# Where a router's last steps run in a Mamba stage that carries expert tiles

### What is the reference?

```python
x = x + attention(layernorm(x))                 # 16 heads, causal
x = x + ffn(layernorm(x))
x = x + mamba(layernorm(x))
x = x + ffn(layernorm(x))

# mamba: 16 states for each of 256 channels
h = dA_t * h + dBx_t                            # a scan over the 512 tokens
y_t = einsum("bdn,bn->bd", h, C_t)

# ffn: 8 experts of width 512, the best 2 of each token
logits = x @ router_w
top_vals, top_idx = top_k(logits, 2)
importance = softmax(top_vals)
out = sum over the two of importance * ((silu(x @ w1) * (x @ w3)) @ w2)
```

### Which lines change?

Of the routing of the batch before, three steps move into the next batch: count on PE and place on DVE at its state 0, weigh on DVE at state 1, the ratio on ACT and the scatter on POOL at state 2. Count gets a bank of its own (tile_u in place of pp), so raise of an expert tile waits until the placing that read that bank is done. In the last batch all routing steps run at earlier states instead (ROUTE_LAST), those moved included. On PE, at state 0 of each batch, the pieces of the expert tile, the count and the first turning of the preparation now stand ahead of the spread of B for state 2, where the turning stood behind it.

```diff
--- before.py
+++ after.py
@@ -69,6 +69,9 @@
 LOADED_FIRST = 5
 INSIDE = LATE + AHEAD_OF_TWO
 XR = 4
+ROUTE = {"stats": 3, "norm": 6, "turn": 9, "turned": 12, "logits": 12, "logits_out": 15, "turn_logits": 13, "choose": 14}
+ROUTE_LAST = {"stats": 2, "norm": 5, "turn": 3, "turned": 6, "logits": 6, "logits_out": 9, "turn_logits": 7, "choose": 8,
+              "count": 10, "place": 10, "weigh": 11, "ratios": 13, "scatter": 12}
 ROW_ID, ROW_W = H, H + 1
 HX = H + 1 + E
 NS, RANK, TAPS = 16, 64, 4
@@ -803,7 +806,7 @@
 
         return QT * (r % self.depth)
 
-    def begin(self, sems, ctx, x, depth, turn_banks, logit_bank, xT=None, level_at=(), full_first=False):
+    def begin(self, sems, ctx, x, depth, turn_banks, logit_bank, xT=None, level_at=(), full_first=False, count_bank=None):
 
         nc = self.nc
 
@@ -816,6 +819,7 @@
 
         self.used = []
         self.turn_banks, self.logit_bank = turn_banks, logit_bank
+        self.count_bank = logit_bank if count_bank is None else count_bank
         self.x, self.depth, self.level_at, self.full_first = x, depth, level_at, full_first
         self.plans, self.ends_done = 0, 1
         NL = len(level_at)
@@ -954,7 +958,7 @@
 
         flat = "p e t -> p (e t)"
         dve.wait_ge(self.counted, r + 1)
-        then(nc.vector.tensor_copy(self.total[:, :, :], self.logit_bank[:, 256:256 + QT * E].rearrange("p (t e) -> p e t", e=E)))
+        then(nc.vector.tensor_copy(self.total[:, :, :], self.count_bank[:, 256:256 + QT * E].rearrange("p (t e) -> p e t", e=E)))
         then(nc.vector.tensor_tensor_scan(self.run[:, :, :].rearrange(flat), self.fresh, self.total[:, :, :].rearrange(flat), 0.0,
                                           ALU.mult, ALU.add))
         then(nc.vector.tensor_tensor(self.run[:, :, :], self.run[:, :, :],
@@ -963,7 +967,7 @@
             nc.vector.tensor_copy(self.levels[:, self.level_at.index(r), :], self.run[:, :, QT - 1]).then_inc(self.level_kept, 1)
         then(nc.vector.tensor_copy(self.free[:, :], self.run[:, :, QT - 1]))
         then(nc.vector.tensor_tensor(self.run[:, :, :], self.run[:, :, :], self.total[:, :, :], ALU.subtract))
-        ins = nc.vector.tensor_tensor(self.place_[:, :, :], self.logit_bank[:, 128:128 + QT * E].rearrange("p (t e) -> p t e", e=E),
+        ins = nc.vector.tensor_tensor(self.place_[:, :, :], self.count_bank[:, 128:128 + QT * E].rearrange("p (t e) -> p t e", e=E),
                                       self.run[:, :, :].rearrange("p e t -> p t e"), ALU.add)
         ins.then_inc(self.placed, 1)
         dve.wait_ge(self.placed, r + 1)
@@ -1159,8 +1163,8 @@
 
         pe.wait_ge(self.both_ready, r + 1)
         b = self.both[:, :, :].rearrange("p t e -> p (t e)")
-        self.nc.tensor.matmul(self.logit_bank[:, 128:128 + QT * E], self.earlier, b, start=True, stop=True)
-        self.nc.tensor.matmul(self.logit_bank[:, 256:256 + QT * E], self.ones, b, start=True, stop=True).then_inc(self.counted, 1)
+        self.nc.tensor.matmul(self.count_bank[:, 128:128 + QT * E], self.earlier, b, start=True, stop=True)
+        self.nc.tensor.matmul(self.count_bank[:, 256:256 + QT * E], self.ones, b, start=True, stop=True).then_inc(self.counted, 1)
 
 
     def _tick(self, n):
@@ -1612,7 +1616,7 @@
         y_added = sem("y_added")
         NW = 9
 
-        way2.begin(sems, ctx, x, XR, [pp, pp], pp, level_at=FULL_AT, full_first=True)
+        way2.begin(sems, ctx, x, XR, [pp, pp], pp, level_at=FULL_AT, full_first=True, count_bank=tile_u)
 
         def schedule(eng, norm, prepare, start, states):
 
@@ -1625,6 +1629,10 @@
             start()
             for b in range(B):
                 states(b, b % 2, b < B - 1, b < B - 2)
+
+        def slot(b, name):
+
+            return (ROUTE_LAST if b == B - 1 else ROUTE)[name]
 
         def tile_step(b, n):
 
@@ -1802,8 +1810,10 @@
                             known(LATE + k)
                     if tile_at(tile_step(b, n), 6) is not None:
                         add_rows(tile_at(tile_step(b, n), 6))
-                if b >= 1:
-                    way2.scatter(pool, b - 1, 1 - par)
+                    if b >= 2 and n == 2:
+                        way2.scatter(pool, b - 2, par)
+                    if b == B - 1 and n == ROUTE_LAST["scatter"]:
+                        way2.scatter(pool, B - 2, 1 - par)
 
             way2.start_pool(pool)
             for i in range(NY - 1):
@@ -1944,14 +1954,17 @@
                         nc.scalar.preload_act_table_set(LN_EXP)
                     between(n, b, par, nxt, more, norm, plain)
                     if b >= 1:
-                        if n == 6:
+                        if n == slot(b, "norm"):
                             way2.inv_std(act, b - 1)
                             way2.normalize_by_act(act, b - 1, 1 - par)
-                        if n in (12, 13):
-                            way2.turned_out(act, b - 1, (n - 12,))
-                        if n == 15:
+                        if n - slot(b, "turned") in (0, 1):
+                            way2.turned_out(act, b - 1, (n - slot(b, "turned"),))
+                        if n == slot(b, "logits_out"):
                             way2.logits_out(act, b - 1)
-                            way2.ratios(act, b - 1)
+                    if b >= 2 and n == 2:
+                        way2.ratios(act, b - 2)
+                    if b == B - 1 and n == ROUTE_LAST["ratios"]:
+                        way2.ratios(act, B - 2)
 
             act.wait_ge(setup, 1)
             schedule(act, norm, prepare, lambda: None, states)
@@ -2042,6 +2055,10 @@
                             scan(b, par, n + 1)
                     if tile_at(tile_step(b, n), 1) is not None:
                         hidden(tile_at(tile_step(b, n), 1))
+                    if b >= 2 and n == 0:
+                        way2.place(dve, b - 2, par)
+                    if b >= 2 and n == 1:
+                        way2.weigh(dve, b - 2, par)
                     if b == FULL_AT[0] + 2:
                         if n == 1:
                             dve.wait_ge(t_known, LATE)
@@ -2050,12 +2067,16 @@
                             way2.read_tables(dve, tile_u)
                     between(n, b, par, nxt, more, norm, {})
                     if b >= 1:
-                        if n == 3:
+                        if n == slot(b, "stats"):
                             dve.wait_ge(y_added, HC * b)
                             nc.vector.memset(pause[:, :], 0.0)
                             way2.stats(dve, b - 1)
-                        if n == 14:
+                        if n == slot(b, "choose"):
                             way2.choose(dve, b - 1)
+                    if b == B - 1 and n == ROUTE_LAST["place"]:
+                        way2.place(dve, B - 2, 1 - par)
+                    if b == B - 1 and n == ROUTE_LAST["weigh"]:
+                        way2.weigh(dve, B - 2, 1 - par)
 
                 if b < 0:
                     return
@@ -2074,9 +2095,6 @@
                     dve.wait_ge(y_turned, HC * b + c + 1)
                     xb = x[:, at(b):at(b) + QT, c * P:(c + 1) * P]
                     nc.vector.tensor_tensor(xb, xb, yp[:, c, :].rearrange("p (i e) -> p i e", i=QT), ALU.add).then_inc(y_added, 1)
-                if b >= 1:
-                    way2.place(dve, b - 1, 1 - par)
-                    way2.weigh(dve, b - 1, 1 - par)
 
             way2.start_dve(dve)
             schedule(dve, norm, {}, start, states)
@@ -2099,7 +2117,7 @@
                     if b >= 1 and c:
                         pe.wait_ge(xp_ready, HC * b + c)
                     elif b >= 3:
-                        pe.wait_ge(way2.placed, b - 2)
+                        pe.wait_ge(way2.both_ready, b - 2)
                     elif b >= 1:
                         pe.wait_ge(z_read, HC * b)
                     for i in range(QT):
@@ -2188,6 +2206,8 @@
             def raise_(i):
                 if i:
                     pe.wait_ge(t_hid, i)
+                if placed_by(begins(i) + 1):
+                    pe.wait_ge(way2.placed, placed_by(begins(i) + 1))
                 if i == LATE:
                     pe.wait_ge(way2.tables_ready, 1)
                 pe.wait_ge(t_raise_in[i % 2], 16 * (i // 2 + 1))
@@ -2210,6 +2230,11 @@
                     last = nc.tensor.matmul(tile_t[:, 0:H], thT[:, c, :], tw[i % 2][2][:, c, :], start=c == 0, stop=c == FC - 1)
                 last.then_inc(t_out, 1)
 
+            def placed_by(g):
+
+                counts = [tile_step(b, 0) for b in range(2, B)] + [tile_step(B - 1, ROUTE_LAST["count"])]
+                return sum(c < g for c in counts)
+
             def expert_step(g):
 
                 for k, step in ((2, turn_hidden), (0, gate), (1, raise_), (3, lower), (-1, turn_x)):
@@ -2219,6 +2244,11 @@
                     pe.wait_ge(t_hid, LATE)
                     way2.widen_tables(pe, tile_u, 1)
 
+            def count(r, g):
+
```

(29 more changed lines are left out.)

### Where does the old version spend its time?

The page is one execution under the profiler, slowest core; times in us unless marked ns, Lnnn a source line. Parts: engine busy times, 40 slices in busy tenths (PEclk is TensorE's granted clock), DMA queues, the critical chain, the costliest instruction groups (busy, mean ns, idle before and its releaser), DMA issues. The chain is left out here.

```text
span 2368.1 us, 28621 instructions
## 1 busy us (share of the span) xinstructions
PE 1952.5 (82%) x8422; PEld 1080.2 (46%) x8423; DVE 1283.1 (54%) x2371; ACT 1034.4 (44%) x1829; POOL 748.9 (32%) x949
## 2 busy tenths in 40 slices
PE   2778888878888569778998888888788886499998
PEld 1334444444444346444544444444344443266665
DVE  4645554654654312205877777777877796222222
ACT  1143434434434222257767575757465663122222
POOL 0001110110120224324535454546344544244443
PEclk9689989989999789889999999999899998699999
DMA  4804044043140164265554545453245452552221
GB/s 141 160 2 97 26 96 90 19 109 69 41 109 11 56 224 93 45 192 168 156 161 123 158 132 156 125 155 96 92 127 152 128 173 64 168 150 44 45 43 24
DMA packets 173546, 249.62 MB, mean 105 GB/s; under 512 B 17872, under 2 KB 120592, under 8 KB 170256
## 3 DMA queue, kind: packets, MB, share of 16 engines
q1 hardware_dynamic: 142896, 203.64, 30.3%
q0 software_dynamic: 30528, 44.49, 9.4%
HBM read 188.21 MB, written 61.55 MB: 105 GB/s over the span
## 5 line engine op out<-in xcount | busy, mean ns | idle before, releaser
L2010 DVE TENSOR_TENSOR_SCAN ma_hs<-ma_dA,ma_dBx 128x1024 f32<-128x1024 f32 x128 | 305.8, 2389 | 0.0
L461 DVE TENSOR_REDUCE rowmax<-mx 128x1 f32<-128x384 f32 (+3 forms) x352 | 211.7, 638 | 150.1 <-PE mx L610 146.6
L389 ACT ACTIVATE probs<-sc 128x384 f32<-128x384 f32 (+1 forms) x384 | 184.1, 528 | 247.8 <-PE sc L641 246.0
L2170 PE MATMUL ma_yp<-ma_hC,cf 128*128 128x512 f32 x512 | 251.3, 614 | 0.0
L2020 DVE TENSOR_TENSOR ma_hC<-ma_hs,ma_bC 128x1024 f32<-128x1024 f32 x128 | 155.9, 1218 | 137.9 <-issue 137.5
L1340 DVE TENSOR_TENSOR f_hid<-f_gate,f_up_p 128x512 f32<-128x512 f32 x76 | 52.3, 688 | 303.1 <-PE f_up_p L1390 303.1
L608 PE MATMUL mx<-KS,QS 96*128 96x384 bf16 (+3 forms) x512 | 147.6, 335 | 66.2 <-DVE rowmax L461 58.5
L653 PE MATMUL O<-probs,V 128*32 128x512 f32 (+3 forms) x1024 | 162.7, 462 | 12.1 <-ACT probs L389 12.1
L1939 ACT ACTIVATE ma_dA<-ma_dt,ma_A 128x511 f32<-128x511 f32 x256 | 170.3, 715 | 0.4
L1181 POOL DMA_INDIRECT expert_rows_f<-f_xh,f_slot_now x128 | 148.7, 1162 | 41.9 <-issue 41.9
L1168 POOL TENSOR_TENSOR f_tick<-cf 128x1 f32<-128x1 f32 x36 | 8.4, 233 | 479.7 <-DVE f_xh L1000 437.9
(11 more groups left out here) (276 smaller groups left out, 3547.9 us busy)
## 6 DMA issues: line engine op xcount, KB each, us to landing
ma_tw<-in_w_dram SPq DMA_DIRECT2D x204, 512.0 KB, 3.9
f_w<-in_w_dram SPq DMA_DIRECT2D x48, 512.0 KB, 5.0
qk_parts<-parts SPq DMA_DIRECT2D x8, 1536.0 KB, 6.1
f_xin<-expert_rows_f POOLq DMA_DIRECT2D x76, 132.5 KB, 2.4
ma_txin<-expert_rows_f SPq DMA_DIRECT2D x68, 132.5 KB, 3.8
QS<-qk_parts SPq DMA_DIRECT2D x16, 384.0 KB, 8.6
KS<-qk_parts SPq DMA_DIRECT2D x16, 384.0 KB, 10.4
QS<-qk_parts SPq DMA_DIRECT2D x16, 256.0 KB, 10.9
```

Of the source, the lines that this page charges most:

```text
L389: nc.scalar.activation(probs[h % 4][:, c0:c1], sc[n][:, 0:c1 - c0], ACT.Exp, scale=HD ** -0.5).then_inc(exp_done, 1)
L461: nc.vector.tensor_reduce(rowmax[:, i, h:h + n], mx[u % 2][:, 0:n * (i + 1) * P].rearrange("p (h k) -> p h k", h=n), AX.X, ALU.max).then_i ...
L2010: nc.vector.tensor_tensor_scan(hs[n % 2][:, :, :].rearrange(flat), dA[n % AHEAD][:, :, :].rearrange(flat), dBx[n % 2][:, :, :].rearrange(f ...
L2170: last = nc.tensor.matmul(yp[:, c, :], ident, hC[n % 2][:, c, :], start=n == 0, stop=n == NS - 1)
```

### What were the times without the change?

| | |
|---|---|
| time, median of 3 | 2370.53 us (2368.95 to 2375.82) |
| profiled execution, its own time | 2370.03 us |
| its span in the trace | 2368.1 us |
| busy: PE, DVE, ACT, POOL | 82%, 54%, 44%, 32% |
| batches 1 to 7 of the Mamba stage | 1195 to 1997 us |
| there, one batch (1539 to 1653 us) | PE 100.49, DVE 88.47, ACT 71.73 us busy, granted clock 0.95 |

### What was predicted before the run?

Bound taken: the Mamba stage's hand-over between DVE and PE. Six batches x 9.1 = 55 us, about 4 for the last batch and 3.6 after it: 62 us, less 3 for new waits, giving 2311 us (range 2290 to 2338).

### What happened to the run time?

New time over old: 0.9728, so faster.

The changed kernel takes 2306.56 us (median of four, 2304.35 to 2308.90) against 2369.88 us of the kernel before: a ratio of 0.9728, 95% interval 0.9709 to 0.9747, about 64 us faster. The profiled execution after spans 2302.4 us (before 2368.1 us).

The account below looks back on a forecast made before the run.

Parts of the forecast that it names:

- The main cause: State 14 to 15 of each batch from the second: ACT waits 9.21 us for the ratio, holding the copy PE needs.
- The size of it: PE's wait before turning the next hidden rows, 6.39 us, plus the slow gate (3.62 - 1.88): 8.1 us per batch removed.
- The edge of the batch: PE's 4.84 us wait behind placing and weighing, partly filled by the first turning: 1 us of it counted per batch.
- The last batch: The last batch has its own wait, about 4 us by estimate, which the change removes.
- new waits: 3 us taken off the gain: squeezed routing in the last batch, and the scatter coming two states later.
- the later scatter: Scatter needed by the late tiles comes two states later; in the slower case these tiles stall for about 20 us.
- The tail: After the last batch, placing and weighing of the batch before no longer stand ahead of the last statistics: 3.6 us.
- The slower outcome of 2385 us: Small DVE operations and later scatter hold PE at each edge as long as the old wait; chance of slower 0.04.

### Why was the prediction right?

**The main cause is the place of one small instruction in ACT's order.** The ratio of the router (0.21 us of ACT) stood at state 15, and ACT, which runs up to four states ahead, came to it about 9 us before DVE had chosen the experts. ACT works its list in order: the copy of an expert's output stood behind the ratio, its input had been ready at 1757.04 us, and it started at 1765.65 us, 1.3 us after the ratio. That copy frees the bank into which PE turns the next hidden rows, so PE stood for 6.39 us, and DVE, which needs PE's spread of C, for 6.99 us. From the trace before:

```profile
1755.15 1.89 PE L2210 MATMUL ma_tile_t<-ma_tw,ma_thT 128*128 128x256 f32 x8
...
1765.65 0.46 ACT L1911 ACTIVATE ma_tyo<-ma_tile_t,ma_trow_share 128x256 f32<-128x256 f32 x1
...
1770.54 0.63 PE L2162 MATMUL ma_bC<-ma_bcs,ma_spread 96*128 96x512 bf16 x1
...
1771.27 1.22 DVE L2020 TENSOR_TENSOR ma_hC<-ma_hs,ma_bC 128x1024 f32<-128x1024 f32 x1 [6.99 <-issue]
```

The prediction said this but for one link: it had DVE wait for the states' sums from PE, and in the rows DVE's product starts behind the spread of C, which stands behind the slow gate in PE's order. Two runs show the cause from both sides: with the ratio alone moved, the kernel before went from 2370.65 to 2312.57 us; with the ratio alone put back in all batches but the last, the changed kernel went from 2306.56 to 2360.81 us. So 54 to 58 of the 64 us are this one move.

The Trainium skill says on its page "Perfetto Trace Analysis", in the section on the tensor engine's instructions, that the queues of ACT, DVE and GpSimd are strictly first in, first out. The trace agrees: the copy began 8.6 us after its own input was there, and only when the ratio had run.

**The size of it: 8.1 us for each batch forecast, 8.5 to 8.9 us measured.** The forecast added PE's wait (6.39 us) and the slowness of the gate behind it (3.62 against 1.88 us). Between the ends of batches 0 and 6 the ratio's move took 51.2 us off in the kernel before and 53.2 us in the changed one, divided by six batches. Split for a batch, PE stood 6.1 to 6.5 us less, close to the 6.39 us forecast, and its matmuls took 2.4 us less, where the one gate that was counted gives 1.7 us: that is the part that was sized too small. With the edge below, 9.1 us were forecast for a batch and 9.4 us measured; one part was too small and the other too large, so the closeness of this sum is partly luck. These windows hold the batches 1 to 7, the first of the kernel before, the second of the changed one (columns: busy us and instructions of PE, weight loads, DVE, ACT, POOL; then the granted clock, the share of the DMA engines and GB/s):

```profile
1193.00:1997.00 804.00, 700.16 (x2245) 365.32 (x2244) 631.91 (x767) 492.04 (x790) 372.94 (x468) 0.94 0.45 132
```

```profile
1191.00:1934.00 743.00, 681.96 (x2239) 355.69 (x2237) 637.77 (x785) 492.60 (x790) 367.66 (x477) 0.98 0.49 144
```

PE does nearly the same matmuls (2245 and 2239 recorded) in 18.2 us less busy time, at a mean granted clock of 0.98 in place of 0.94, and is idle for 61.0 us in place of 103.8 us. So of the 61 us by which the window is shorter, about 43 are idle time that went and 18 are matmuls that ran faster. Most of the 18 us belong to the ratio: with it alone moved, the matmuls of batches 1 to 6 took 597.5 us in place of 612.0 us. Right behind the old wait the granted clock was 0.50, that is 1.2 of 2.4 GHz; after the change it is 1.00 in the same piece of the batch, where PE works through (before, then after):

```profile
1766.20:1771.00 4.80, 4.75 (x10) 2.45 (x11) 0.00 (x0) 3.36 (x6) 0.00 (x0) 0.50 0.00 2
```

```profile
1719.70:1724.50 4.80, 4.80 (x16) 2.43 (x15) 4.39 (x16) 4.10 (x5) 1.79 (x6) 1.00 0.68 180
```

"TensorE: Matmul & The Clock Gate" of the Trainium skill, in the section "HAM oscillation — how this bites in real kernels", tells of a kernel in which the matmuls behind each wait for a transfer start at the lower clock, so that the wait is paid a second time. The trace agrees for this wait for ACT: 3.62 us of gate behind it against 1.88 us without it.

**The edge of the batch: 1 us for each batch forecast, 0.5 to 0.8 us measured.** Here PE waited 4.84 us for DVE, nearly as long as at the ratio, but DVE was working all the while: placing, weighing, then the next product with B. The change did not take this wait away. At four of the six edges it only cut it into 0.42, 0.74 and 3.55 us, 4.71 us in sum, and at the other two PE stands about 2 us less. Nor did PE's new order by itself bring anything: the changed kernel with the spread of B ahead of the turning again took 2307.78 us against 2306.56 us (no difference), and the kernel before with the turning ahead of the spread took 2375.15 us against 2370.65 us (a ratio of 1.0017, slightly slower), where full pay for the wait would have been 29 us. All parts of the change but the ratio take 3.0 us off batches 1 to 6 while the ratio stands in its old place, and 5.0 us when it has been moved; which of them does it is not shown.

**The last batch: about 4 us forecast, 3.5 us measured, from two parts.** The forecast gave its 4 us as an estimate and showed no row for it. The trace before has this wait: there, too, the ratio stood in the way (for 11.87 us), and PE waited 5.38 us for the copy behind it.

```profile
1986.52 1.08 PE L2203 MATMUL ma_tile_t<-cf,ma_thid 128*128 128x128 f32 x4 [5.38 <-ACT ma_tyo L1911]
```

With the ratio alone moved the last batch fell by 6.1 us (98.99 to 92.91 us); with the whole change it stands at 95.50 us, 2.6 us longer than that. A likely reason is that the placing and weighing of the batch before now lie inside it too (DVE is busy for 87.91 us there in place of 85.15 us), but no run took them out alone. The prediction had put 3 us aside for new waits, in this batch and from the later scatter.

**The tail: 3.6 us forecast, 3.5 us measured.** Placing and weighing no longer stand between the last sum and the last statistics (3.47 us from the forming of y to the statistics, before 6.94 us), and all that follows moves up by that. If the 2.6 us in the last batch are theirs, this part of the change is nearly a draw.

**The later scatter did not hold up the late expert tiles.** The batch in which they begin (batch 5) fell by 10.2 us, the most of all. The slower outcome of 2385 us that the prediction named did not come, though at most edges PE does stand about as long as before: DVE works through that time, and in batch 5 no wait of PE for the late tiles' rows shows.

### What carries over to other kernels?

- A tiny instruction that waits is as dear as everything that stands behind it in its engine's order. Where an engine runs ahead of the one that it waits for, ask what the next instruction in its list frees for a third engine, and put the waiting one where its input has long been made.
- Before counting a wait of one engine, see what the engine that it waits for, or that waits for it, does meanwhile. During PE's 6.39 us behind the ratio DVE stood still too, and taking the cause away gave 8.5 to 8.9 us each. During PE's 4.84 us at the edge DVE worked throughout, and the change mostly split the wait (4.71 us in sum): all that was changed besides the ratio gave 0.5 to 0.8 us.
- A wait of TensorE behind which its clock is lower is paid again in the matmuls that follow (18 of 61 us here). Add all of them to the sum, not only the first, at the durations that the trace shows at either clock.

### What was not expected?

Moving the first turning ahead on PE in the kernel before made it no faster but slightly slower (ratio 1.0017, 1.0006 to 1.0029). In its trace PE's wait for dBx falls from 46.6 to 31.1 us, but turning and placing share a PSUM bank (PSUM is the memory that PE writes its results to), and the turning now waits 9.2 us in all for the placing. With the counts in a bank of their own, as in the change, the trace shows no such wait. Why most executions are slower, and not only no faster, stays open: the trace is of one of the quicker ones.
